# Sixteen-head cross attention on one core: TensorE's order by key tile instead of by query half

### Which function is being tuned?

```python
def _L1_xattn_ref(x, context, ln_gamma, ln_beta, w_q, w_kv, w_out, b_out, gate):   # HEADS 16, DH 64, DIM 128
    xn = _layernorm(x, ln_gamma, ln_beta)
    q = (xn @ w_q).reshape(B, SQ, NUM_HEADS, DIM_HEAD)
    kv = context @ w_kv
    k, v = jnp.split(kv, 2, axis=-1)
    ...
    scores = jnp.einsum('bqhd,bkhd->bhqk', q * SCALE, k)
    attn = jax.nn.softmax(scores, axis=-1)
    out = jnp.einsum('bhqk,bkhd->bqhd', attn, v).reshape(B, SQ, INNER)
    return (out @ w_out + b_out) * jnp.tanh(gate[0])
...
x = x + _L0_xattn_ref(ctx_1024, ctx_1024, _layernorm(x, axis=-1), ...)      # one head of 128
x = x + _L0_ffn_ref(_layernorm(x, axis=-1), ...)                            # 8 experts, top 2
x = x + _L1_xattn_ref(_layernorm(x, axis=-1), ctx_1024, ...)                # x (1, 1024, 128), ctx_1024 (1, 6404, 128)
x = x + _L1_ffn_ref(x, ...)
```

### What does the change do?

TensorE, ScalarE and VectorE go through the 51 tiles of a pair instead of the 102 groups. In the turn of tile t TensorE makes a first maximum entry, the scores of both halves of tile t + 1, a second entry, the weighted sums of half 0 of tile t, a third entry (one tile in four) or a piece of side work, and the weighted sums of half 1. The number of entries for each four tiles stays 8, in the pattern 1, 2, 3, 2. The q of a later pair is rounded and split in two halves of 512, each with its own release. GpSimd's list is unchanged. `aux_order`, which counts the fills of `aux`, follows the new order and is left out here.

```diff
-def entry_first(n):
-    b, i = divmod(n, 8)
-    if n == 2 * BODY_GROUPS * SPANS:
-        return n
-    if b < CHUNKS and i > 0:
-        return 8 * b + (i - 1 if i < 5 else i)
+def entries_at(t):
+    b, i = divmod(t, 4)
+    if b == CHUNKS:
+        return (ENTRIES, None, None) if i == 0 else (None, None, None)
+    if b > CHUNKS:
+        return None, None, None
+    return ((None, 8 * b, None), (8 * b + 1, 8 * b + 2, None), (8 * b + 3, 8 * b + 4, 8 * b + 5),
+            (8 * b + 6, 8 * b + 7, None))[i]
+def side_work(p, t):
+    b, i = divmod(t, 4)
+    more = p + 1 < PAIRS
+    if i == 3 and 4 <= b < CHUNKS and more:
+        return "tail", p + 1, b - 4
+    if i == 1 and b == 3 and more:
+        return "last", p + 1
+    if i == 1 and b == 0 and p > 0:
+        return "sums", p - 1
+    if i == 1 and b == 2 and p > 0:
+        return "spread", p - 1
+    if i == 1 and b == 5 and p + 2 < PAIRS:
+        return "q", p + 2, 0
     return None
-def entry_extra(n):
-    b, i = divmod(n, 8)
-    return 8 * b + 4 if b < CHUNKS and i == 4 else None
 
 
...
                           start=True, stop=True).then_inc(aux_full, 1)
 
             def make_q(pair):
-                aux_free("q", pair)
+                aux_free("q", pair, 0)
                 for h in range(HALVES):
-                    last = pe.matmul(aux[:, h, :], g.w_q[:, pair * P:(pair + 1) * P],
-                                     g.xnT[:, h * BANK:(h + 1) * BANK], start=True, stop=True)
-                last.then_inc(aux_full, 1)
+                    pe.matmul(aux[:, h, :], g.w_q[:, pair * P:(pair + 1) * P],
+                              g.xnT[:, h * BANK:(h + 1) * BANK], start=True, stop=True).then_inc(aux_full, 1)
 
             def add_up(p):
 
...
                 last.then_inc(aux_full, 1)
 
             project(0, 0)
-            scores(0, 0)
+            for h in range(HALVES):
+                scores(0, h)
             for p in range(PAIRS):
-                for n in range(GROUPS):
-                    b, i = divmod(n, 8)
-                    if i == 0 and b < CHUNKS:
-                        project(p, b + 1)
-                    find_max(p + 1, entry_first(n))
-                    if n == GROUPS - 4 and p + 1 < PAIRS:
+                for t in range(TILES + 1):
+                    first, second, third = entries_at(t)
+                    if t % 4 == 0 and t < 4 * CHUNKS:
+                        project(p, t // 4 + 1)
+                    find_max(p + 1, first)
+                    if t == TILES - 1 and p + 1 < PAIRS:
                         project(p + 1, 0)
-                    if n + 1 < GROUPS:
-                        scores(p, n + 1)
-                    elif p + 1 < PAIRS:
-                        scores(p + 1, 0)
-                    find_max(p + 1, entry_extra(n))
-                    if i == 2 and 4 <= b < CHUNKS and p + 1 < PAIRS:
-                        find_last(p + 1, b - 4)
-                    if n == 26 and p + 1 < PAIRS:
-                        project_last(p + 1)
-                    if n == 6 and p > 0:
-                        add_up(p - 1)
-                    if n == 22 and p > 0:
-                        spread(p - 1)
-                    if n == 46 and p + 2 < PAIRS:
-                        make_q(p + 2)
-                    weighted(p, n)
+                    for h in range(HALVES):
+                        if t < TILES:
+                            scores(p, 2 * t + 2 + h)
+                        elif p + 1 < PAIRS:
+                            scores(p + 1, h)
+                    find_max(p + 1, second)
+                    weighted(p, 2 * t)
+                    find_max(p + 1, third)
+                    work = side_work(p, t)
+                    if work is not None:
+                        if work[0] == "tail":
+                            find_last(p + 1, work[2])
+                        if work[0] == "last":
+                            project_last(p + 1)
+                        if work[0] == "sums":
+                            add_up(p - 1)
+                        if work[0] == "spread":
+                            spread(p - 1)
+                        if work[0] == "q":
+                            make_q(p + 2)
+                    weighted(p, 2 * t + 1)
             add_up(PAIRS - 1)
             spread(PAIRS - 1)
 
...
             def round_q(pair):
-                act.wait_ge(aux_full, full["q", pair])
-                act.activation(g.q1[pair % QRING][:, :].rearrange("p (b n) -> p b n", b=2), aux, ACT.Copy)\
-                    .then_inc(q_rounded, 1)
+                for h in range(HALVES):
+                    act.wait_ge(aux_full, full["q", pair, h])
+                    act.activation(g.q1[pair % QRING][:, h * BANK:(h + 1) * BANK], aux[:, h, :], ACT.Copy)\
+                        .then_inc(q_rounded, 1)
 
             def copy_output(p, h):
                 act.wait_ge(pv_done, GROUPS * p + GROUPS - 1 + h)
...
                 act.activation(o_raw[:, h, :], o_banks[:, h, :], ACT.Copy).then_inc(o_copied, 1)
 
             round_keys(0, 0)
-            exp(0, 0)
+            for h in range(HALVES):
+                exp(0, h)
             for p in range(PAIRS):
-                for n in range(GROUPS):
-                    b, i = divmod(n, 8)
-                    if i == 0 and b < CHUNKS:
-                        round_keys(p, b + 1)
-                    keep_rise(p + 1, entry_first(n))
-                    if n == GROUPS - 4 and p + 1 < PAIRS:
+                for t in range(TILES + 1):
+                    first, second, third = entries_at(t)
+                    if p > 0 and t == 0:
+                        for h in range(HALVES):
+                            copy_output(p - 1, h)
+                    if t % 4 == 0 and t < 4 * CHUNKS:
+                        round_keys(p, t // 4 + 1)
+                    keep_rise(p + 1, first)
+                    if t == TILES - 1 and p + 1 < PAIRS:
                         round_keys(p + 1, 0)
-                    if p > 0 and n < HALVES:
-                        copy_output(p - 1, n)
-                    if n + 1 < GROUPS:
-                        exp(p, n + 1)
-                    elif p + 1 < PAIRS:
-                        exp(p + 1, 0)
-                    keep_rise(p + 1, entry_extra(n))
-                    if n == 26 and p + 1 < PAIRS:
+                    for h in range(HALVES):
+                        if t < TILES:
+                            exp(p, 2 * t + 2 + h)
+                        elif p + 1 < PAIRS:
+                            exp(p + 1, h)
+                        if h == 0:
+                            keep_rise(p + 1, second)
+                    keep_rise(p + 1, third)
+                    work = side_work(p, t)
+                    if work is not None and work[0] == "last":
                         round_last(p + 1)
-                    if n == 46 and p + 2 < PAIRS:
+                    if work is not None and work[0] == "q":
                         round_q(p + 2)
             for h in range(HALVES):
                 copy_output(PAIRS - 1, h)
...
             def split_q(pair):
-                dve.wait_ge(q_rounded, pair - 1)
-                dve.tensor_tensor(g.q2[pair % QRING][:, :].rearrange("p (b n) -> p b n", b=2), aux,
-                                  g.q1[pair % QRING][:, :].bitcast(F32).rearrange("p (b n) -> p b n", b=2), ALU.subtract)\
-                    .then_inc(aux_dve, 1)
+                for h in range(HALVES):
+                    cols = slice(h * BANK, (h + 1) * BANK)
+                    dve.wait_ge(q_rounded, 2 * (pair - 2) + h + 1)
+                    dve.tensor_tensor(g.q2[pair % QRING][:, cols], aux[:, h, :], g.q1[pair % QRING][:, cols].bitcast(F32),
+                                      ALU.subtract).then_inc(aux_dve, 1)
 
             def gather(p, n):
                 G, t, h, ci, keys = group(p, n)
...
 
             split_keys(0, 0)
             for p in range(PAIRS):
-                for n in range(GROUPS):
-                    b, i = divmod(n, 8)
-                    larger(p + 1, entry_first(n))
-                    gather(p, n)
-                    if i == 0 and b < CHUNKS:
-                        split_keys(p, b + 1)
-                    if n == GROUPS - 6 and p + 1 < PAIRS:
+                for t in range(TILES + 1):
+                    first, second, third = entries_at(t)
+                    larger(p + 1, first)
+                    gather(p, 2 * t)
+                    if t % 4 == 0 and t < 4 * CHUNKS:
+                        split_keys(p, t // 4 + 1)
+                    if t == TILES - 1 and p + 1 < PAIRS:
+                        split_keys(p + 1, 0)
+                    larger(p + 1, second)
+                    gather(p, 2 * t + 1)
+                    if t == 4 * CHUNKS and p + 1 < PAIRS:
                         shift_by(p + 1)
-                    if n == GROUPS - 4 and p + 1 < PAIRS:
-                        split_keys(p + 1, 0)
```

(124 more changed lines are left out.)

### What did one profiled run look like?

One profiled execution on the slowest core, in us unless ns is written; L12 is line 12 of the kernel. 1 busy time (PEld: TensorE's weight loads), 2 busy tenths in 40 slices (PEclk: granted clock), 3 DMA queues, 4 the chain that ended last, 5 costly groups with the idle time before them and its releaser, 6 DMA issues. The chain is left out here.

```text
span 2656.4 us, 37445 instructions
## 1 busy us (share of the span) xinstructions
PE 2494.7 (94%) x12584; PEld 1163.9 (44%) x12584; DVE 1610.2 (61%) x2920; ACT 1553.4 (58%) x2001; POOL 1068.1 (40%) x925
## 2 busy tenths in 40 slices
PE   5899794999999999999999999999999999999996
PEld 3566594333444444444444444444444444443334
DVE  7533425786666766666666666666766666665443
ACT  0243331445777677767767676777676767765551
POOL 0000015101444444544444444444444444457880
PEclk8999897999999999999999999999999999999997
DMA  1000110342000000000000000000000000000002
GB/s 63 0 0 0 42 40 26 147 174 92 13 16 11 17 21 13 15 13 25 13 15 21 13 15 17 21 13 15 13 25 13 12 16 24 14 15 24 17 7 79
DMA packets 81743, 74.88 MB, mean 28 GB/s; under 512 B 4857, under 2 KB 65049, under 8 KB 81185
## 3 DMA queue, kind: packets, MB, share of 16 engines
q1 hardware_dynamic: 81568, 72.67, 8.1%
HBM read 41.71 MB, written 30.95 MB: 27 GB/s over the span
## 5 line engine op out<-in xcount | busy, mean ns | idle before, releaser
L1095 POOL TENSOR_TENSOR den<-den,p_ring 128x416 f32<-128x416 f32 (+1 forms) x800 | 979.6, 1225 | 934.6 <-ACT p_ring L1251 934.6
L1251 ACT ACTIVATE p_ring<-banks_d 128x1024 f32<-128x1024 f32 (+1 forms) x816 | 835.6, 1024 | 190.2 <-PE banks_d L1116 124.4
L1130 PE MATMUL banks_d<-p_ring,v 128*64 128x512 f32 (+1 forms) x3264 | 880.2, 617 | 4.5 <-ACT o_raw L1285 4.4
L1328 DVE CUSTOM_DVE_ANT_0 rise<-banks_d,rise 128x512 f32<-128x512 f32 x672 | 464.2, 691 | 473.9 <-PE banks_d L1153 473.9
L1351 DVE TENSOR_TENSOR den<-den,p_ring 128x608 f32<-128x608 f32 (+1 forms) x800 | 641.2, 803 | 126.8 <-ACT p_ring L1251 126.4
L1261 ACT ACTIVATE rise<-banks_d 128x512 f32<-128x512 f32 x672 | 402.1, 598 | 328.8 <-PE banks_d L1153 328.8
L1116 PE MATMUL banks_d<-q,kk 64*128 64x512 f32 x3264 | 540.4, 405 | 0.0
L1153 PEld LDWEIGHTS banks_d<-ahead,q 64*128 64x128 f32 x1344 | 129.1, 183 | 544.1 <-issue 420.6
L1153 PE MATMUL banks_d<-ahead,q 64*128 64x512 f32 x1344 | 338.8, 493 | 26.7 <-DVE maxbuf L1328 15.5
L1116 PEld LDWEIGHTS banks_d<-q,kk 64*128 64x128 f32 x3264 | 293.1, 185 | 134.9 <-issue 98.5
L1116 PE MATMUL banks_d<-q,kl 64*128 64x512 f32 x1632 | 329.1, 393 | 0.0
(11 more groups left out here) (219 smaller groups left out, 1871.3 us busy)
## 6 DMA issues: line engine op xcount, KB each, us to landing
v_scratch<-v_stage SPq DMA_DIRECT2D x100, 256.0 KB, 2.0
v<-v_scratch SPq DMA_DIRECT2D x96, 256.0 KB
o_scratch<-o_raw SPq DMA_DIRECT2D x8, 512.0 KB, 3.9
o_all<-o_scratch SPq DMA_DIRECT2D x8, 512.0 KB, 7.4
up<-in_c_fc SPq DMA_DIRECT2D x8, 256.0 KB, 2.7
down<-in_c_proj SPq DMA_DIRECT2D x8, 256.0 KB, 3.0
ctxT<-in_ctxT SPq DMA_DIRECT2D x1, 1602.0 KB, 10.8
ctxT<-in_ctxT SPq DMA_DIRECT2D x1, 1600.0 KB, 7.4
```

The costliest lines, as they stand in the source:

```text
L1095: pool.tensor_tensor(acc, acc, new, ALU.add).then_inc(den_pool, 1)
L1130: last = pe.matmul(o_banks[rows, h, :], v[0:keys, ci % VRING, t % 4, rows], p_ring[0:keys, G % RING, head * BANK:(head + 1) * BANK], start ...
L1251: act.activation(p_ring[0:keys, G % RING, :].rearrange("p (b n) -> p b n", b=2), s_banks[0:keys, 2 * h:2 * h + 2, :], ACT.Exp, scale=scale ...
L1328: dve.tensor_tensor_reduce(out=rise[:, head, :], in0=aux[:, head, :], in1=rise[:, head, :], scale=1.0, scalar=-3.0e38, op0=ALU.add, op1=AL ...
```

### What were the times without the change?

| what | value |
|---|---|
| median of 3 runs | 2658.53 us |
| profiled execution: its own time / span of its trace | 2658.1 us / 2656.4 us |
| TensorE matmul busy | 2494.7 us (94%) |
| TensorE weight loads busy (beside matmuls) | 1163.9 us (44%) |
| VectorE busy | 1610.2 us (61%) |
| ScalarE busy | 1553.4 us (58%) |
| GpSimd busy | 1068.1 us (40%) |
| granted TensorE clock, mean | 0.974 |

### What was predicted before the run?

The prediction took TensorE as the bound, busy 253.08 of 260 us. From 2658.5 us it subtracted 43 us of turns and 39 us of waits, giving 2576, and with a little kept back forecast 2583 us, range 2545 to 2640.

### Did it help?

The edit saved 4.4% of the run time.

The changed kernel takes 2540.09 us (median of 4 runs, 2538.14 to 2541.95) against 2658.27 us before: a ratio of 0.9557, 95% interval 0.9541 to 0.9574. It is faster by 118 us, 36 us more than the two terms of the forecast's sum together.

A forecast was written before the change was run, and what follows sets the result against it.

The forecast's parts named there:

- the two terms of the forecast's sum: On TensorE, 43 us saved by fewer turns and 39 us by waits counted as gone, taking 2658.5 to 2576 us.
- the price of a turn: On TensorE, switching between 64-row products and weighted sums, there and back, costs about 0.2 us, from two late starts.
- The count of turns: On TensorE, 102 turns a pair become 51 plus about 24: 27 fewer, 5.4 us a pair, 43 us for eight.
- The term for the waits: TensorE's waits at second entries and the maximum's rest vanish: some 20 a pair at about 0.28 us, 39 us in seven.
- The 7 us kept back for new waits at the projections: A little kept back for new waits at the projections, moving the sum of 2576 us to the forecast 2583 us.
- The rival that was named: Second and third entries, 60 a pair, wait for ScalarE or VectorE, costing 151 us, ending near 2727 us; slower: chance 0.14.

### Why was the prediction wrong?

The direction was right. The range, 2545 to 2640 us around 2583, missed the measured 2540 us by 5 us at its low end: the gain was 118 us where 75 were forecast. The main cause of the gain is the one that was named, fewer turns of TensorE between the 64-row score products and the weighted sums. It was priced too low.

The step that failed is the price of a turn. The prediction took 0.2 us: 0.11 when the entry after weighted sums starts late and 0.09 when the weighted sums after scores do. It had no third part, inside the weighted sums: in the kernel before their blocks never stand two in a row, so its trace has nothing to compare one with. The changed kernel gives the comparison: two blocks in a row take 1.87 us, one alone took 1.01 us, so 0.15 us belonged to the turn as well. A turn is 0.34 to 0.36 us by the traces. With the turns put back in the last pair of heads alone, where nothing waits for the shared banks, the kernel took 2558.5 us instead of 2540.1: 18.4 us for 49 turns, against 9.8 us at the price of the prediction. In the traces that last pair took 274.3 us instead of 257.6, 0.34 us a turn, and a key tile in it 3.81 us apart and 3.47 us together.

The count of turns was right for the seven pairs that have maximum entries beside them: blocks of weighted sums fell from 102 to about 75 a pair. For the last pair the prediction used the same 27, although nothing stands there between the two sums but two pieces of side work; 49 went. By the measured price the turns are 27 x 7 x 0.34 to 0.36, or 64 to 68 us, and 17 us in the last pair: 81 to 85 us where 43 were written.

The term for the waits was too large. The prediction counted 39 us at 20 places a pair as gone, since a block of weighted sums or two scores would stand between entries. Those places no longer wait, but their successors do: 0.32 us at the first entry of the fourth tile and 0.42 us at the projection after the maximum's rest. Waits of this kind fell from 9.5 to 6.7 us a pair, 20 us in seven pairs, half of what was counted. The 7 us kept back for new waits at the projections had a part of the place and not the size: 6.7 us in each of seven pairs are 47 us. Their cause was not foreseen: VectorE's second addition of a tile now begins while GpSimd's is still running and takes 1.28 us instead of 0.79, so VectorE comes late to the shared banks. With GpSimd's additions left out these waits were gone and the kernel took 2488.6 us, 51.5 us less.

The q in two halves was left out of the sum. It is worth 0.97 us in each of six pairs by the traces, 6 us: TensorE waits 0.49 us after such a q and 1.46 us before the change. With q put back whole the kernel took 2548.1 us, which by itself can't tell 6 us from none; in its trace the seven pairs took 5.2 us longer.

Together: 81 to 85 us of turns, 20 us of waits and 6 us of q make 107 to 111 of the 118 us. The two errors in the sum went against each other, some 40 us too little for the turns and 19 us too much for the waits, which is why the forecast came as near as it did. The start, which runs the same program, differed by 4.4 us between the two profiled executions, which is scatter; the rest is not assigned.

The rival that was named, second and third entries each waiting on ScalarE or VectorE, did not come about: the second ones start 0.23 us after the scores. That the order of TensorE carries the gain is shown by a run with scores and weighted sums taken apart again in every pair and all else of the change kept: 2648.6 us, 10 us under the kernel before, of which the q in halves is some 6. In that run the old waits came back together with the turns, so the split of its 108 us into turns and waits is read from the traces and rests on the last-pair run for the price.

### What carries over to other kernels?

To price a change of shape on a busy TensorE, compare the start-to-start length of a block standing alone with its length inside a run of its own kind, on both sides of the change and inside the block: here 0.15 of some 0.35 us sat in the block that looked uniform. Count the removed places pair by pair, because a stage that lacks the side work has another count. When a wait is taken away from one place, follow the buffer to its next user before calling it gone.

### What did the runs show of the hardware?

TensorE loaded weights ahead within a run of products of one shape: in the changed kernel the load for the second half's scores starts at 1515.95 us and their first product at 1516.18, although a semaphore wait, met by then, stands between the two halves. At each change between 64-row products and weighted sums in that turn the load starts with its product (1515.15 and 1517.21). A change there and back cost 0.34 to 0.36 us here, with no clock change (the granted clock is 1.00 in the last pair of both kernels, from 2384 to 2430 us). The Trainium skill, "TensorEngine Tiling (Array Packing)", Key Properties, says that a change of tiling mode drains TensorE. The trace agrees that the engine pays at each such change. How much is drain and how much the late weight load, or the step to the f32 weighted sums, no run here tells apart.

VectorE and GpSimd hold each other up when both add two SBUF tiles, and the addition that begins second is the one that takes longer. In the timeline of the changed kernel:

```profile
1517.50 1.07 POOL L1105 TENSOR_TENSOR den<-den,p_ring 128x416 f32<-128x416 f32 x1 [1.27 <-ACT p_ring L1266]
...
1517.94 1.28 DVE L1374 TENSOR_TENSOR den<-den,p_ring 128x608 f32<-128x608 f32 x1
...
1518.91 1.25 POOL L1105 TENSOR_TENSOR den<-den,p_ring 128x416 f32<-128x416 f32 x1 [0.34 <-ACT p_ring L1266]
```

VectorE began 0.63 us before GpSimd ended (1518.57) and needed 0.65 us more after that, where the whole addition takes 0.79 us alone; GpSimd's next one, begun while VectorE's still ran, took 1.25 us instead of 1.07. In the last pair of the kernel before VectorE began first, and there it kept its 0.79 us and GpSimd paid:

```profile
2396.83 0.79 DVE L1351 TENSOR_TENSOR den<-den,p_ring 128x608 f32<-128x608 f32 x1 [1.11 <-ACT p_ring L1251]
2396.88 1.68 POOL L1095 TENSOR_TENSOR den<-den,p_ring 128x416 f32<-128x416 f32 x1 [0.23 <-ACT p_ring L1251]
```

In the first seven pairs of the changed kernel's trace 414 of VectorE's 698 additions began with more than 0.2 us of GpSimd's still to run: at the median 0.64 us were left, and the addition took 0.50 us longer. About the last 0.14 us of the other's addition cost nothing. In the kernel before the two overlapped often too, but 417 of 699 began with only some 0.13 us of GpSimd's left, and VectorE's additions kept a median of 789 ns. The Trainium skill, "SBUF — State Buffer", Who interferes with whom, says that a VectorE instruction with two SBUF inputs contends with a GpSimd instruction that reads SBUF, and that the order of issue decides which of them blocks. The trace agrees.
